# A three-layer graph network with layer norms: bias copied into the PSUM bank by ScalarE, prelu in one instruction, and another order of the units in layer three

**Profiler page.** The page is one execution under the profiler, slowest core; times in us unless marked ns, Lnnn a source line. Parts: engine busy times, 40 slices in busy tenths (PEclk is TensorE's granted clock), DMA queues, the critical chain, the costliest instruction groups (busy, mean ns, idle before and its releaser), DMA issues.

```text
span 2121.4 us, 30987 instructions
## 1 busy us (share of the span) xinstructions
PE 2040.8 (96%) x10302; PEld 1684.3 (79%) x10302; DVE 1768.1 (83%) x2603; ACT 1218.7 (57%) x2565; POOL 1523.5 (72%) x1198
## 2 busy tenths in 40 slices
PE   6998999999999999999999999999999999999992
PEld 4877888888888788888888888887788888888881
DVE  7868999999899788777777777789888999899992
ACT  3854544554444455444444444468887777777774
POOL 2888888888888656555555555468888888888886
PEclk8999999999999999999999999999999999999996
DMA  5557666666666545444444444355655555555542
GB/s 180 198 201 238 204 220 229 212 213 201 212 203 208 156 157 172 163 146 146 146 146 145 146 149 149 124 184 209 218 209 199 198 192 196 199 199 195 190 165 87
DMA packets 180942, 387.46 MB, mean 183 GB/s; under 512 B 20107, under 2 KB 20552, under 8 KB 180782
## 3 DMA queue, kind: packets, MB, share of 16 engines
q1 hardware_dynamic: 142222, 271.80, 37.2%
q0 software_dynamic: 38560, 113.67, 16.1%
HBM read 220.81 MB, written 164.79 MB: 182 GB/s over the span
## 4 chain that ended last, share of the span: by engine, by line
PE 76%; POOL 5%; DVE 3%; issue 2%; ACT 0%; POOLq 0%; ACTq 0%; DVEq 0%
PE ps_z L390 63%; PE ps_t L371 7%; PE ps_s L383 5%; POOL y L667 2%; POOL out L684 1%; PE ps_z L408 1%; POOL rstd L661 1%; DVE hout L796 1%; DVE o_sb L838 1%; POOL orstd L673 1%; DVE y L791 1%; DVE hT_lo L773 0%; DVE ps_z L783 0%; POOL omove L676 0%; DVE sumT L822 0%
## 5 line engine op out<-in xcount | busy, mean ns | idle before, releaser
L390 PE MATMUL ps_z<-w_hi,hT_hi 128*128 128x512 f32 x1884 | 763.0, 405 | 3.8 <-DVE y L791 3.8
L390 PE MATMUL ps_z<-w_lo,hT_hi 128*128 128x512 f32 x1884 | 746.6, 396 | 0.0
L390 PE MATMUL ps_z<-w_hi,hT_lo 128*128 128x512 f32 x1884 | 745.2, 396 | 0.0
L504 ACT ACTIVATE junk<-ps_z 128x512 f32<-128x512 f32 x471 | 280.1, 595 | 733.0 <-DVE ps_z L783 591.0
L667 POOL TENSOR_TENSOR y<-y,shift 128x1024 f32<-128x1024 f32 (+1 forms) x237 | 576.0, 2430 | 173.7 <-DVE y L791 170.4
L796 DVE SCALAR_TENSOR_TENSOR hout<-hout,slope_less,y 128x1024 f32<-128x1024 f32 (+1 forms) x237 | 455.9, 1924 | 3.5 <-ACT hout L519 3.5
L390 PEld LDWEIGHTS ps_z<-w_hi,hT_lo 128*128 128x128 f32 x1884 | 354.8, 188 | 85.7
L390 PEld LDWEIGHTS ps_z<-w_hi,hT_hi 128*128 128x128 f32 x1884 | 356.0, 189 | 77.3 <-issue 2.6
L390 PEld LDWEIGHTS ps_z<-w_lo,hT_hi 128*128 128x128 f32 x1884 | 355.6, 189 | 76.0
L661 POOL TENSOR_TENSOR rstd<-veps,minus_half 128x2 f32<-128x2 f32 (+1 forms) x237 | 261.4, 1103 | 205.0 <-ACT veps L510 204.3
L783 DVE TENSOR_TENSOR ps_z<-ps_z,bias_rows 128x512 f32<-128x512 f32 x314 | 213.5, 691 | 186.5 <-PE ps_z L390 172.0
(11 more groups left out here) (133 smaller groups left out, 2210.7 us busy)
## 6 DMA issues: line engine op xcount, KB each, us to landing
h_scratch<-hout SPq DMA_DIRECT2D x156, 512.0 KB
hin<-h_scratch SPq DMA_DIRECT2D x156, 512.0 KB
x_by_slot<-hin SPq DMA_DIRECT2D x78, 512.0 KB
o_sb<-x_by_slot SPq DMA_DIRECT2D x78, 512.0 KB, 4.0
rowtab<-edge_row_table SPq DMA_DIRECT2D x60, 256.0 KB
stage<-in_WrT SPq DMA_DIRECT2D x3, 1024.0 KB
stage<-in_WlT SPq DMA_DIRECT2D x3, 1024.0 KB
hin<-in_x,node_get POOLq DMA_INDIRECT x157
```

The lines of the kernel that those rows point to most:

```text
L390: mm = pe.matmul(acc, a[:, k, :], ww[:, k, :], start=start, stop=stop and k == KC - 1 and a is a_lo)
L504: nc.scalar.activation(junk[j][:], ps_z[u.r2][:, j, :], ACT.Square, accum_out=ssq[u.r2][:, j:j + 1]).then_inc(squared, 1)
```

**Starting point.**

| what | value |
|---|---|
| time, median of 3 runs | 2121.67 us |
| time of the profiled execution | 2123.23 us |
| its span | 2121.4 us |
| mean granted TensorE clock, share of full speed | 0.985 |
| TensorE (PE) busy | 2040.8 us, 96% |
| VectorE (DVE) busy | 1768.1 us, 83% |
| GpSimd (POOL) busy | 1523.5 us, 72% |
| ScalarE (ACT) busy | 1218.7 us, 57% |

**Reference program.**

```python
def _sage_conv(h, src, dst, Wl, bl, Wr):
    msg = h[src]
    s = segment_sum(msg, dst, num_segments=N_NODES)
    cnt = segment_sum(ones((src.shape[0], 1)), dst, num_segments=N_NODES)
    agg = s / maximum(cnt, 1.0)
    return agg @ Wl.T + bl + h @ Wr.T

h, residual = x, 0.0
for Wl, bl, Wr, g, b in params:              # three layers
    h = residual + _sage_conv(h, src, dst, Wl, bl, Wr)
    h = layer_norm(h, g, b)                  # mean, variance + 1e-5, gain, shift
    h = where(h >= 0, h, a_prelu * h)
    residual = h
out = layernorm(x + h)                       # no gain, no shift
```

**Modification.** The bias no longer comes by VectorE's addition or by TensorE's product: ScalarE copies the centred bias into the PSUM buffer as soon as VectorE has read the unit two before, and all products accumulate on it. Four products of zeros at the start set the banks up. Prelu becomes max(slope x y, y) in one instruction of VectorE, without ScalarE's Relu; for slopes over 1 a sign of -1 is folded into gain, shift, the later weights and the last sum. The variances and powers of a unit's norm and of the last norm of an earlier unit are taken in one instruction each, with the last norm one slot earlier. The mean of the last norm moves from ScalarE to VectorE. Layer three takes eight plain units, and then each edge unit with two or three plain ones behind.

```diff
+    def order(lead):
+        left, among = len(plain_units) - lead - 1, len(edge_units)
+        first = [lead + max(min(2 * i, left), left * i // among) for i in range(among + 1)]
+        units = plain_units[:lead]
+        for i, tiles in enumerate(edge_units):
+            units += [tiles, *plain_units[first[i]:first[i + 1]]]
+        return units + plain_units[-1:]
+
     LEAD = len(plain_units) - 2 * len(edge_units) + 1
...
+    ORDERS = [order(LEAD)] * (L - 1) + [order(8)]
...
             def product_self(u, j):
...
-                reach(pe, gained, Unit(u.no - 2).ahead + j + 1 if u.no >= 2 else 0)
-                acc = ps_z[u.r2][:, j, :]
-                own_bias = u.l == L - 1
-                if own_bias:
-                    pe.matmul(acc, ones_full[:], bias_full[:], start=True, stop=False)
-                mm = mm3(acc, hT_hi[u.r2][:, j], hT_lo[u.r2][:, j], 2 * u.l, not own_bias, not u.edge)
+                pe.wait_ge(filled, u.ahead + j + 1)
+                mm = mm3(ps_z[u.r2][:, j, :], hT_hi[u.r2][:, j], hT_lo[u.r2][:, j], 2 * u.l, not u.edge)
...
+            def fill(u, j):
+
+                if j >= u.n:
+                    return
+                if u.no >= 2:
+                    before = Unit(u.no - 2)
+                    act.wait_ge(gained, min(before.ahead + j + 1, before.upto))
+                nc.scalar.copy(ps_z[u.r2][:, j, :], bias_rows[:, u.l, :]).then_inc(filled, 1)
...
-            for T in range(-1, UNITS + 5):
+            for T in range(-1, UNITS + 4):
                 last, ahead, u = Unit(T - 1), Unit(T + 1), Unit(T)
                 if last.exists:
                     square(last, 1)
-                    variance(last)
+                if 0 < T < UNITS + 4:
+                    variance(T)
                 if ahead.exists:
                     take_high(ahead)
-                old = Unit(T - 2)
-                if old.exists:
-                    part(old)
-                old = Unit(T - 5)
+                old = Unit(T - 4)
                 if old.exists:
                     out_norm(old, 0)
                     out_norm(old, 1)
-                old = Unit(T - 4)
+                if ahead.exists:
+                    fill(ahead, 0)
+                old = Unit(T - 3)
                 if old.exists:
-                    out_mean(old)
                     out_square(old, 0)
                     out_square(old, 1)
-                    out_variance(old)
+                if ahead.exists:
+                    fill(ahead, 1)
...
-            def root(u):
-                pool.wait_ge(veps_done, u.no + 1)
-                reach(pool, gained, Unit(u.no - 2).upto if u.no >= 2 else 0)
-                nc.gpsimd.tensor_tensor(rstd[u.r2][:, 0:u.n], veps[u.r2][:, 0:u.n], minus_half[:, 0:u.n],
+            def root(T):
+                last, old, at = stats(T)
+                pool.wait_ge(veps_done, T)
+                before, old_before, _ = stats(T - 2)
+                if before.exists:
+                    pool.wait_ge(gained, before.upto)
+                if old_before.exists:
+                    pool.wait_ge(o_done, old_before.o_upto)
+                nc.gpsimd.tensor_tensor(rstd[(T - 1) % 2][:, at], veps[(T - 1) % 2][:, at], minus_half[:, at],
                                         ALU.pow).then_inc(rstd_done, 1)
+                if old.exists:
+                    pool.wait_ge(rstd_done, T)
+                    nc.gpsimd.tensor_tensor(omove[old.ring][:, 0:old.n], oneg[old.ring][:, 0:old.n],
+                                            rstd[(T - 1) % 2][:, 2:2 + old.n], ALU.mult).then_inc(o_move, 1)
...
-            def add_bias(u, j):
-                if u.l == L - 1 or j >= u.n:
-                    return
-                dve.wait_ge(z_ready, u.ahead + j + 1)
-                acc = ps_z[u.r2][:, j, :]
-                nc.vector.tensor_tensor(acc, acc, bias_rows[:, u.l, :], ALU.add).then_inc(biased, 1)
...
+            def sign_affine():
+
+
+                then(nc.vector.tensor_scalar(sign[:], slope[:], 1.0, -2.0, ALU.is_gt, ALU.mult))
+                then(nc.vector.tensor_scalar(sign[:], sign[:], 1.0, None, ALU.add))
+                nc.vector.tensor_scalar(shift[:], shift[:], sign[:, 0:1], None, ALU.mult).then_inc(affine_signed, 1)
+                nc.vector.tensor_scalar(gain[:], gain[:], sign[:, 0:1], None, ALU.mult).then_inc(affine_signed, 1)
...
             def prelu(u):
-                dve.wait_ge(parted, u.no + 1)
-                nc.vector.scalar_tensor_tensor(hout[u.r3][:, 0:u.n, :], hout[u.r3][:, 0:u.n, :], slope_less[:, 0:1],
-                                               y[u.r2][:, 0:u.n, :], ALU.mult, ALU.add).then_inc(h_done, 1)
+                dve.wait_ge(shifted, u.no + 1)
+                if u.no - 3 < UL * (L - 1):
+                    reach(dve, h_stored[u.r3], 16 * (u.no // 3))
+                nc.vector.scalar_tensor_tensor(hout[u.r3][:, 0:u.n, :], y[u.r2][:, 0:u.n, :], slope[:, 0:1],
+                                               y[u.r2][:, 0:u.n, :], ALU.mult, ALU.max).then_inc(h_done, 1)
```

More of the change, by code:

```diff
@@ L29, in build_program @@
 def build_program(nc, x, wT, bl, g, b, a_prelu, ident_in, const_in, edge_cols_in, edge_last_in, edge_rows_in,
-                  edge_no_in, row_select_in, out):
+                  edge_no_in, out):
     N, D = x.shape
@@ L42, in build_program @@
     UNITS = L * UL
+    def order(lead):
[5 more added lines that the diff above has]
+        return units + plain_units[-1:]
     LEAD = len(plain_units) - 2 * len(edge_units) + 1
     assert LEAD >= 20
[L47 to L53, removed]
+    ORDERS = [order(LEAD)] * (L - 1) + [order(8)]
+    AHEAD = [[sum(len(t) for t in units[:i]) for i in range(UL)] for units in ORDERS]
+    MADE_AT = [{tiles[0]: l * UL + pos for pos, tiles in enumerate(units)} for l, units in enumerate(ORDERS)]
+    EDGE_AT = [MADE_AT[l][tiles[0]] for l in range(L) for tiles in edge_units]
     class Unit:
@@ L62, in __init__ @@
             self.l, self.pos = divmod(no, UL)
-            self.tiles = ORDER[self.pos]
+            self.tiles = ORDERS[self.l][self.pos]
             self.n = len(self.tiles)
             self.edge = self.tiles[0] < ET
-            self.ahead = NT * self.l + AHEAD[self.pos]
+            self.ahead = NT * self.l + AHEAD[self.l][self.pos]
             self.upto = self.ahead + self.n
@@ L102, in build_program @@
         shift = sb("shift", [P, L, D])
-        bias_rows = sb("bias_rows", [P, L - 1, D])
-        bias_full = sb("bias_full", [P, D], F32R)
-        bias_raw = sb("bias_raw", [2, D])
+        bias_rows = sb("bias_rows", [P, L, D])
+        nought = sb("nought", [P, D], F32R)
         bias_neg = sb("bias_neg", [P, L])
-        row_select = sb("row_select", [2, 1])
         ones_full = sb("ones_full", [P, P], F32R)
         slope = sb("slope", [P, 1])
-        slope_less = sb("slope_less", [P, 1])
-        minus_half = sb("minus_half", [P, 2])
+        sign = sb("sign", [P, 1])
+        minus_half = sb("minus_half", [P, 4])
         eps = sb("eps", [P, 1])
@@ L119, in build_program @@
         junk = [sb(f"junk{i}", [P, D]) for i in range(2)]
-        ssq = [sb(f"ssq{i}", [P, 2]) for i in range(2)]
-        veps = [sb(f"veps{i}", [P, 2]) for i in range(2)]
-        rstd = [sb(f"rstd{i}", [P, 2]) for i in range(2)]
+        ssq = [sb(f"ssq{i}", [P, 4]) for i in range(2)]
+        veps = [sb(f"veps{i}", [P, 4]) for i in range(2)]
+        rstd = [sb(f"rstd{i}", [P, 4]) for i in range(2)]
         osum = [sb(f"osum{i}", [P, 2]) for i in range(OB)]
-        ossq = [sb(f"ossq{i}", [P, 2]) for i in range(OB)]
         oneg = [sb(f"oneg{i}", [P, 2]) for i in range(OB)]
-        oveps = [sb(f"oveps{i}", [P, 2]) for i in range(OB)]
-        orstd = [sb(f"orstd{i}", [P, 2]) for i in range(OB)]
         omove = [sb(f"omove{i}", [P, 2]) for i in range(OB)]
@@ L217, in build_program, with stats @@
         assert len(PUT_SLOT) == ET and PUT_SLOT[-1] + 2 < EDGE_AT[len(edge_units)] - SRC_AHEAD
+        def stats(T):
+            last, old = Unit(T - 1), Unit(T - 4)
+            if old.exists and old.l < L - 1:
+                old = Unit(-1)
+            return last, old, slice(0 if last.exists else 2, 4 if old.exists else 2)
         ident_in_sem, const_in_sem = sem("ident_in_sem"), sem("const_in_sem")
         cols_in, rows_in, affine_in, bias_in = sem("cols_in"), sem("rows_in"), sem("affine_in"), sem("bias_in")
[L222 to L225, removed]
+        stage_in, w_mean, w_high, w_low, w_diag, w_signed = (
+            sem("stage_in"), sem("w_mean"), sem("w_high"), sem("w_low"), sem("w_diag"), sem("w_signed"))
+        bias_mean, bias_moved, seeded, filled = sem("bias_mean"), sem("bias_moved"), sem("seeded"), sem("filled")
         ready, prep, small, row_step = sem("ready"), sem("prep"), sem("small"), sem("row_step")
@@ L273, in load_h @@
                     return
-                source = u.no - UL
+                source = MADE_AT[u.l - 1][u.tiles[0]]
```

(83 more changed lines are left out.)

67 lines of the change are left out of this document (27 added, 40 removed).

**Predicted.** TensorE, busy for 2040.8 us or 96% of the span, was taken to set the pace. Bias products, head lag, VectorE, drain and signs summed as 2121.7 - 37 - 5 + 8 - 5 + 3 = 2086 us, range 2073 to 2108 us.

**Outcome.** The edit saved 1.8% of the run time.

The changed kernel takes 2085.14 us (median of 4 runs, 2084.6 to 2085.17), the kernel before 2122.07 us beside it: a ratio of 0.9824, 95% interval 0.9812 to 0.9837, or 36.9 us less. The profiled execution has a span of 2082.8 us, 38.6 us less than before.

A forecast was written before the change was run, and what follows sets the result against it.

The forecast's parts named there:

- The bias products free 37 us, nearly all on the path: Layer three: taking one bias product of 0.235 us out of each of 157 tiles frees 37 us of TensorE.
- The 8 us taken back for VectorE: Layer three: VectorE, at 80 to 90% or more, arrives last in some units once TensorE is 5% faster; 8 us added.
- Eight units at the head in place of twenty take the lag away, 5 us: Head of layer three: with eight plain units and one power for both norms, the lag behind GpSimd nearly goes, 5 us.
- the 6 us of a dozen units: Head of layer three, kernel before: GpSimd's 7.5 us against TensorE's 6.9 us, some 0.5 us lag in each unit.
- a second power of 0.66 us off GpSimd: Plain units at the head of layer three: one power for both norms takes 0.66 us off GpSimd.
- VectorE's bias addition gives nothing in layer two: Layers one and two: the addition leaves VectorE, but TensorE runs almost without gaps there, so no gain.
- ScalarE's work is about even: ScalarE, busy for 57%, gets 471 copies and loses the Relu and small operations, about even.
- the way to the other side that was named: All 237 units: copy behind normalisation frees the bank late; 0.3 us each, 71 us, ends about 2157 us; slower given 0.07.
- The drain 5 us shorter: End of the kernel: the drain gets one slot and some small operations shorter, about 5 us.
- the signs 3 us longer: Start of the kernel: the signs of gain and shift cost some 3 us.

**Why the prediction was right in its time and wrong in its terms.**

The time forecast was 2086 us, and 2085.14 us was measured, because misses in opposite directions cancel; that it came within 1 us is luck. **The 36.9 us have two main sources of like size.** One is unintended: dropping a 32-byte tile moved the operands of TensorE's products to starts in SBUF at which a product of layers two and three takes 0.228 in place of 0.233 us; with 32 bytes of padding alone the changed kernel took 2099.6 us, 14.0 us more. The other is the intended one, the 157 bias products taken out of layer three: put back as products of zeros they cost 10.2 us in the new order of units and 21.0 us in the old one.

By the runs the change can be walked in three steps. The changed kernel with layer three in the order of the kernel before (twenty plain units, then each edge unit with two) and with the products put back took 2098.9 us, 24.6 us less than the kernel before; in its trace layer one is 10.3 us longer, layer two 16.5, layer three 10.3 and the drain 5.9 us shorter. The 10.3 us of layer three are about what the pace gives, an estimate of 2364 products by 0.2332 - 0.2285 us, 11 us, so the bias by ScalarE and the single power gave that layer next to nothing by themselves. Taking the products out gave 21.0 us. The new order then gave back 8.3 us. The three come to 37.3 us, against 36.9 us by the medians; they must, as each is the difference of two of the runs. In the finished kernel the padding and the products, each put back alone, cost 24.2 us together. They weren't put back both at once, so how much of the rest the one hides of the other is open.

- *The bias products free 37 us, nearly all on the path.* The mechanism was right, the size was not: 10.2 us as built. VectorE is busy for 640 of 672 us of layer three, and once TensorE was shorter, units waited for VectorE, ScalarE's copy and GpSimd's power; TensorE idles 15.3 us there, 9.5 us of them until a copy of the bias is done, and with the products put back 0.8 us. The 8 us taken back for VectorE were too few: 27 of the 37 us did not show in the new order and 16 in the old one.
- *Eight units at the head in place of twenty take the lag away, 5 us.* Wrong in its sign. In the kernel before the lag stood in seven units of 7.5 us against 6.93, 4 us and not the 6 us of a dozen units. Inside the new head the units do run at 6.35 us, but the groups of three plain units that take up the others lose 1.8 us each. With layer three alone in the old order the kernel took 2075.9 us, 8.3 us less, of which about 6 us lie in layer three and the drain and the rest in layer one, where the two programs are the same. The step looked only at the place that the lag left, not at where the units went. Its other half, a second power of 0.66 us off GpSimd, was halved: the common power takes 1.32 us on average, the two before took 0.94 and 0.72 us.
- *VectorE's bias addition gives nothing in layer two.* Nearly right: layer two fell by 16.5 us, but with 32 bytes of padding put back it is at 655.7 us, 4.3 us below the kernel before. Those 4 us lie at the start of the layer, where one unit before took 10.1 us. The other 12.2 us are the address.
- *ScalarE's work is about even.* True of its busy time (1218.7 and 1207.5 us) and wrong for the time. The copies wait for the normalisation in front of ScalarE's other work, so in layer one a weight's split came late (ScalarE still for 4.14 us, then TensorE idle for 3.34 us, the unit 5 us longer) and ahead of the first edge unit TensorE waited 2.89 us for the copy. Layer one became 11.1 us longer. This is the way to the other side that was named, a bank that comes free late for each of the 237 units. It came in a few units of layer one and in 17 waits of layer three, 9.5 us in all, and in layer two not at all: TensorE is busy for all but 0.1 us there.
- *The drain 5 us shorter, the signs 3 us longer.* 2.9 us, as the new order of layer three costs the drain 2.5 us, and nothing: the first transposes start at 31.91 us, before at 32.33.
- *Not in the forecast at all:* the pace of the products. The rows read from the kernel before gave no sign that 0.233 us was not their floor.

**What to carry to other kernels.**

Compare the pace of identical instructions before looking for the cause of a gain: if it changed, undo the layout alone with a padding tile, or the gain is put down to the wrong part of the change. When an engine that sets the pace gets shorter, price each freed instruction by the engine that comes next, at the place where it stood; the 157 products here were worth between a quarter and a little over half of their time. And where an order of work is spread out, count what the new neighbours lose as well as what the old place gains.

**What the runs showed of the hardware.**

TensorE's pace on 128x512 fp32r products depends on where their operands start in SBUF: 0.2267 to 0.2343 us from start to start in layer two, at a granted clock of 1.00, with the tiles moved by 32 to 608 bytes. Neither a multiple of 64 nor one of 128 for both starts is enough (0.2330 and 0.2308 us in layer two of the kernel before with such padding, 0.2278 us in the changed kernel). In these kernels the pace goes with the distance of the two starts: 0.2267 to 0.2281 us at a multiple of 256 bytes, 0.2323 to 0.2327 us at 128 more. With every start at a multiple of 128 in the kernel before, the products of the transposed rows were the fast ones in layer one (0.2281 against 0.2327 us for the message sums) and the slow ones in layer two (0.2323 against 0.2268 us), where only the weights start elsewhere. Why the distance counts isn't shown.
